# State recurrences regrouped as 32 channels by 4 states, their inputs multiplied by B with time on the partitions and turned back by TensorE

## The chip, the cores and the metric

The kernel runs on one core of a Trainium2 chip. The metric is the device time of one launch in microseconds. Five engines matter: TensorE (PE), VectorE (DVE), ScalarE (ACT), GpSimd (POOL) and SyncE (SP), whose queue issues most DMAs.

## The reference

The input is x with 8 rows of 1024 time steps of 128 values. A bidirectional Mamba block is followed by a mixture of 8 experts (two per token). For each direction the block computes, with 256 channels d and 16 states n:

```python
xp, z = split(layer_norm(x) @ W_in + b_in)         # 256 channels each
xp = silu(causal_conv(xp, taps=4))
dt, B, C = split(xp @ W_xproj)                     # 64, 16, 16 columns
delta = softplus(dt @ W_dt + b_dt)
h[t, d, n] = exp(delta[t, d] * A[d, n]) * h[t-1, d, n] + delta[t, d] * xp[t, d] * B[t, n]
y[t, d] = sum_n h[t, d, n] * C[t, n] + xp[t, d] * D[d]
out = x + (y * silu(z)) @ W_out + b_out
```

The second direction runs over time backwards. A gated sum of both directions and the residual give x3. The experts then work on the normalised x3. They are the same in both kernels.

## The kernel before, in words

`mamba` works through 8 rows, and each row in four units (`UNITS`): two directions, each in two chunks of 512 steps. A unit has 256 * 16 = 4096 recurrences, which are 32 groups (slots) of 128 partitions by 512 steps. A group is 8 channels by 16 states. There are 8 * 4 * 32 = 1024 slots. Rows 1 to 6 are a hardware loop. Each engine has its own program in a written order, and the engines wait for each other by semaphores.

For one slot s:

- PE spreads delta and u = delta * xp over the 16 states: `replicate_delta` (L1161, into PSUM tile `D`, 3 buffers) and `replicate_u` (L1171, into PSUM tile `U`, 2 buffers). It multiplies `stackD` and `stackU` by a matrix of ones and zeros, `sel`. The stacks hold a high and a low part of each value, split by ACT, DVE and POOL (L681, L686, L921, L464, L471) and moved to other partitions by 16 DMAs per unit.
- ACT makes the decay exp(A * delta) in place in `D` (`decay`, L696).
- DVE makes the input (`scan_input`, L931: `dbx` = `U` * `Brep`, where `Brep` holds B of every step on the partition of its state), and runs the recurrence (`scan`, L946: `hs` from `D` and `dbx`). In the first chunk of a direction the scan starts at zero; in the second it starts from `carry`.
- POOL takes two slots together (`two_groups`, L488: `hs` times `Crep`, 128x1024). In the first chunk of a direction it first copies the last step into `carry` (L484).
- PE sums over the states (`reduce`, L1183, four slots at a time, into `Y`). `hs` has 8 buffers, so scan s waits for the reduction that holds slot s-8.

Once per half unit DVE adds the skip term xp*D (L956) and the gate (L959). While unit u scans, the same engines prepare unit u+1: convolution products (L1102), tanh and silu, the softplus of delta on ACT, DVE (L909, L914) and POOL (L449), the product u (L457), the products for B and C, and z. Once per row come the layer norms (L840, L990, L996 and others on DVE).

The line numbers are those of the profile. The core of DVE's program per slot is:

```python
for n in inputs_made(s):
    scan_input(b, n)          # L931
scan(b, s)                    # L946
```

Of the kernel before, what the change touches and what calls it, by code (L numbers as in the profile page):

```python
# [23 lines left out]
F32 = mybir.dt.float32  # L24
# [12 lines left out]
CPG = P // NS  # L37
GPH = P // CPG
GROUPS = NH * GPH
# [3 lines left out]
HRING, XRING, DRING = 8, 8, 3  # L43
# [32 lines left out]
def group_of(g):  # L76


    half, j = divmod(g, GPH)
    tile, r = j % 4, j // 4  # L80
    jj = 4 * tile + r
    return half, jj, jj % 8, 2 * half + jj // 8, tile, r

SHIFT = GROUPS + 9
DECAY_BUFFER = [(s + SLOTS) % DRING if s < SHIFT else s % DRING for s in range(SLOTS)]


def decay_buffer(s):

    own = DECAY_BUFFER[s]
    return own, max(e for e in range(s - 2 * DRING, s) if DECAY_BUFFER[e % SLOTS] == own)

AHEAD = [0] * 14 + [1, 2, 3, 4, 4, 3, 2, 1] + [0] * 10


def inputs_made(s):

    return range(s + 1 + AHEAD[(s - 1) % GROUPS], s + 2 + AHEAD[s % GROUPS])


# [20 lines left out]
STACK_DMAS = 4 * 16  # L127
LOADS = 21 * 16
PREP_DVE = 39

# [5 lines left out]
def mamba(nc, ctx, ident, cols, mhalf, x, ln_w, ln_b, W_in, b_in, conv_w, conv_b, W_xproj, W_dt,  # L136
# [10 lines left out]

    rows = sb("rows", [P, P])
    sel = sb("sel", [P, 8, P], F32R)
    red = sb("red", [P, 4, 32])  # L150
# [8 lines left out]
    Wdtx = sb("Wdtx", [P, 2, NH, RANK])  # L159
    Wbc = sb("Wbc", [P, 2, NH, 2, P])  # L160
# [4 lines left out]
    halfD = sb("halfD", [P, 4])  # L165
    halfbg = sb("halfbg", [P, 1])
# [13 lines left out]
    Brep = sb("Brep", [P, 2, CH])  # L180
    Crep = sb("Crep", [P, 2, CH])
    dtT = sb("dtT", [RANK, CH])
# [14 lines left out]
    dbx = sb("dbx", [P, XRING, CH])  # L197
# [78 lines left out]
    reduced = sig("reduced", SLOTS // 4)
    yd_ready = sig("yd_ready", UNITS * NH)
# [23 lines left out]

    block = ctx.enter_context(nc.Block())
# [3 lines left out]
    def _(sp):  # L306
# [12 lines left out]
        load(rows[C_A:C_A + 2 * GROUPS, :], A_log.rearrange("d (g c) n -> (d g) (c n)", c=CPG))  # L319
# [20 lines left out]
        def stacks(b, u, half):  # L340


            sp.wait_ge(drep_ready.sem, drep_ready.at(b, GROUPS * (u - 1) + GPH * (half + 1)))
            sp.sem_inc(sp_ticks.sem, 1)
            sp.wait_ge(urep_ready.sem, urep_ready.at(b, GROUPS * (u - 1) + GPH * (half + 1)))
            sp.sem_inc(sp_ticks.sem, 1)
            k = NH * u + half + 1
            for hi, lo, hi_ready, lo_ready, made_lo, stack, signal in (
                    (dhi, dlo, dhi_ready, dlo_ready[half], u + 1, stackD, dstack_loaded[half]),
                    (uhi, ulo, uhi_ready, ulo_ready, k, stackU, ustack_loaded[half])):  # L350
                sp.wait_ge(hi_ready.sem, hi_ready.at(b, k))
                sp.sem_inc(sp_ticks.sem, 1)
                sp.wait_ge(lo_ready.sem, lo_ready.at(b, made_lo))
                sp.sem_inc(sp_ticks.sem, 1)
                for a in range(2):
                    for level, part in enumerate((hi, lo)):
                        sp.dma_start(stack[64 * level:64 * level + 64, 2 * half + a, :].bitcast(F32),
                                     part[64 * a:64 * a + 64, half, :].bitcast(F32)) \
                            .then_inc(signal.sem, 16)
# [4 lines left out]
        def store_x3(b):  # L364
            sp.wait_ge(x3_ready.sem, x3_ready.at(b, 1))
            sp.sem_inc(sp_ticks.sem, 1)
            sp.dma_start(dram_row(x3_rows, b), x3[:, :, :]).then_inc(x3_stored.sem, 16)
            sp.wait_ge(x3_stored.sem, x3_stored.at(b, 16))
            sp.sem_inc(sp_ticks.sem, 1)

        def row(b, next_row, last_end):
            for u in range(UNITS):
                stacks(b, u, 1)
                if u == 1 and next_row:
                    load_x(b + 1)
                if u == 2 and last_end:
                    load_residual(b - 1)
                if u < UNITS - 1:
                    stacks(b, u + 1, 0)
                elif next_row:  # L380
                    stacks(b + 1, 0, 0)
                if u == 3 and last_end:
                    store_x3(b - 1)

        stacks(0, 0, 0)
        row(0, True, False)
        with nc.sync.Fori(1, ROWS - 1) as b:
            row(b, True, True)
        row(ROWS - 1, False, True)
        load_residual(ROWS - 1)  # L390
        store_x3(ROWS - 1)

    @block.gpsimd
    def _(pool):
        nc.gpsimd.memset(ident[:, :], 0.0).then_inc(made["zeros_made"].sem, 1)
        nc.gpsimd.memset(sel_f, 0.0).then_inc(made["zeros_made"].sem, 1)
        nc.gpsimd.memset(red[:, :, :], 1.0).then_inc(made["zeros_made"].sem, 1)
# [3 lines left out]
        pool.wait_ge(made["zeros_made"].sem, 6)  # L401
# [3 lines left out]
        s4 = sel_f.rearrange("p k (d n) -> p k d n", n=NS)  # L405
        for i, base in enumerate((0, -64)):
            nc.gpsimd.affine_select(out=s4, in_=s4, compare_op=ALU.not_equal, fill=1.0, base=base,
                                    pattern=[[-CPG, 8], [-1, CPG], [0, NS]], channel_multiplier=1) \
                .then_inc(made["masks_made"].sem, 1)
            pool.wait_ge(made["masks_made"].sem, i + 1)  # L410
# [1643 lines left out]
```

## Time and profile before

| what | value |
|---|---|
| time, median of 3 runs | 2985.71 us (2981.59 to 2988.47) |
| profiled execution, its time | 2984.4 us |
| its span | 2982.6 us |
| mean granted TensorE clock | 0.875 of full speed |
| busy: PE, DVE, ACT, POOL | 75%, 87%, 52%, 67% |
| first scan starts | 71.1 us |
| last scan starts | 2355.7 us |

The span is the time between the first and the last instruction in the records. Busy shares are averages over the Mamba part (to about 2357 us) and the experts behind it.

### The profile page before, as it was taken

Reading aid. Unit: us, or ns where it says so; the run is one execution under the profiler, and the core shown is the slowest. Engines: PE = TensorE matmul, PEld = TensorE weight load, DVE = VectorE, ACT = ScalarE, POOL = GpSimd, SP = SyncE. Lnnn points to the kernel's source line nnn. Section 1 sums busy time; section 2 is a strip of 40 time slices with the busy share of each in tenths; the row PEclk is TensorE's granted clock in tenths of the full one; section 3 lists DMA queues with packets and bytes.
Section 4 is the critical chain, followed back from the end, with each engine's and each line's share of the span. In section 5 each row is a group of like instructions: output and inputs, shape, how many; then the busy total and the mean of one; then the engine's idle time right before and its main releaser. Section 6 shows DMA issues by size and latency. Waiting matters only on the chain. (4 is left out here: it accounts for less than half of the span.)

```text
span 2982.6 us, 35840 instructions
## 1 busy us (share of the span) xinstructions
PE 2246.6 (75%) x8313; PEld 1080.2 (36%) x8313; DVE 2582.1 (87%) x3968; ACT 1536.2 (52%) x2698; POOL 2010.7 (67%) x1538
## 2 busy tenths in 40 slices
PE   4878888788878787777788878878887732899940
PEld 2333333333333333333333323333332232799930
DVE  3999999999999999999999999999999664455753
ACT  4556555555555555555555655565555201456631
POOL 2867767767776676768676767676767337463776
PEclk9989898989998899899898989898988655899975
DMA  6111111111111111111111111111111045676842
GB/s 217 42 37 29 29 36 36 29 36 35 36 28 37 36 42 29 38 39 39 36 30 36 36 36 29 36 42 32 41 31 34 14 119 179 231 256 232 259 125 65
DMA packets 126367, 204.92 MB, mean 69 GB/s; under 512 B 18189, under 2 KB 60425, under 8 KB 125833
## 3 DMA queue, kind: packets, MB, share of 16 engines
q1 hardware_dynamic: 117704, 173.71, 20.7%
q0 software_dynamic: 8192, 16.79, 2.0%
q10 hardware_dynamic: 256, 12.06, 1.2%
q8 instruction: 74, 1.21, 0.2%
q14 instruction: 141, 1.15, 0.1%
HBM read 98.67 MB, written 48.78 MB: 49 GB/s over the span
## 5 line engine op out<-in xcount | busy, mean ns | idle before, releaser
L488 POOL TENSOR_TENSOR hs<-hs,Crep 128x1024 f32<-128x1024 f32 x512 | 1238.9, 2421 | 352.5 <-DVE hs L946 331.3
L696 ACT ACTIVATE D<-D,negA 128x512 f32<-128x512 f32 x1024 | 674.0, 660 | 768.0 <-PE D L1161 751.7
L1171 PE MATMUL U<-stackU,sel 128*128 128x512 f32 x1024 | 638.6, 628 | 138.8 <-DVE dbx L931 117.0
L1161 PE MATMUL D<-stackD,sel 128*128 128x512 f32 x1024 | 507.3, 495 | 301.4 <-DVE hs L946 298.7
L931 DVE TENSOR_TENSOR dbx<-U,Brep 128x512 f32<-128x512 f32 x1024 | 679.8, 671 | 36.4 <-PE U L1171 36.0
L946 DVE TENSOR_TENSOR_SCAN hs<-D,carry,dbx 128x512 f32<-128x512 f32 x512 | 650.0, 1273 | 18.5 <-PE Y L1183 18.2
L946 DVE TENSOR_TENSOR_SCAN hs<-D,dbx 128x512 f32<-128x512 f32 x512 | 618.5, 1211 | 5.1 <-PE Y L1183 4.4
L1171 PEld LDWEIGHTS U<-stackU,sel 128*128 128x128 f32 x1024 | 208.2, 203 | 698.5 <-DVE dbx L931 463.5
L1161 PEld LDWEIGHTS D<-stackD,sel 128*128 128x128 f32 x1024 | 210.7, 206 | 622.3 <-DVE hs L946 578.5
L1183 PE MATMUL Y<-hs,red 128*32 128x512 f32 x2048 | 312.2, 681 | 3.7 <-POOL hs L488 3.7
L1102 PE MATMUL W<-x2T,Wk 128*128 128x512 f32 x512 | 263.4, 619 | 5.0 <-DVE Wk L881 5.0
L2001 PEld LDWEIGHTS Ob<-wbuf,hT 128*128 128x128 f32 x1472 | 192.0, 191 | 17.7 <-issue 1.9
L2001 PE MATMUL Ob<-wbuf,hT 128*128 128x128 f32 x1472 | 193.6, 275 | 1.1 <-ACT hT L1679 1.1
L449 POOL TENSOR_TENSOR w1p<-ex,w1p 128x512 f32<-128x512 f32 x64 | 81.6, 1275 | 157.4 <-ACT w1p L668 153.8
L484 POOL COPY carry<-hs 128x2 f32<-128x2 f32 x256 | 63.6, 248 | 173.1 <-DVE hs L946 173.0
L1991 PE MATMUL Hb<-xhi,w1s 128*128 128x512 f32 x368 | 160.8, 438 | 0.0
L1581 POOL DMA_INDIRECT xg_scratch<-xln,slot x128 | 128.5, 1004 | 43.4 <-issue 36.0
L1607 POOL DMA_INDIRECT ya<-yg_scratch,slot x128 | 128.7, 1006 | 36.9 <-issue 36.9
L1860 DVE TENSOR_TENSOR Ob<-Ob,wbuf 128x512 f32<-128x512 f32 x46 | 32.1, 699 | 109.3 <-PE Ob L2001 109.3
L1102 PEld LDWEIGHTS W<-x2T,Wk 128*128 128x128 f32 x512 | 102.1, 201 | 56.1 <-issue 37.1
L681 ACT ACTIVATE dhi<-lg 128x512 fp32r<-128x512 f32 x64 | 40.3, 630 | 152.8 <-DVE lg L914 152.7
L1679 ACT ACTIVATE hT<-Hb,wbuf 128x512 f32<-128x512 f32 x184 | 116.1, 683 | 0.0
(202 smaller groups left out, 3194.1 us busy)
## 6 DMA issues: line engine op xcount, KB each, us to landing
w1s<-w1tab_scratch SPq DMA_DIRECT2D x46, 512.0 KB, 3.8
wbuf<-wtab_scratch SPq DMA_DIRECT2D x46, 450.0 KB, 4.5
stackD<-dhi SPq DMA_DIRECT2D x128, 128.0 KB, 2.3
stackD<-dlo SPq DMA_DIRECT2D x128, 128.0 KB, 2.4
stackU<-uhi SPq DMA_DIRECT2D x128, 128.0 KB, 2.3
stackU<-ulo SPq DMA_DIRECT2D x128, 128.0 KB, 2.4
xtile<-xg_scratch SPq DMA_DIRECT2D x46, 256.0 KB, 2.8
yg_scratch<-ytile SPq DMA_DIRECT2D x46, 256.0 KB, 2.4
```

Of the source, the lines that this page charges most:

```text
L488: nc.gpsimd.tensor_tensor(h, h, Crep[:, u % 2:u % 2 + 1, :].to_broadcast([P, 2, CH]), ALU.mult) \
L696: nc.scalar.activation(D[:, k, :], D[:, k, :], ACT.Exp, scale=negA[:, at:at + 1]) \
L931: nc.vector.tensor_tensor(dbx[:, s % XRING, :], U[:, s % 2, :], Brep[:, u % 2, :], ALU.mult) \
L946: nc.vector.tensor_tensor_scan(directed(hs[:, s % HRING, :], d), directed(D[:, decay_buffer(s)[0], :], d), directed(dbx[:, s % XRING, :], ...
L1102: product = nc.tensor.matmul(W[:, half, :], Wk[:, d, k, P * half:P * half + P], x2T[:, at:at + CH], start=(k == 0), stop=(k == TAPS - 1))
L1161: nc.tensor.matmul(D[:, to, :], sel[:, k, :], stackD[:, q, :], start=True, stop=True) \
L1171: nc.tensor.matmul(U[:, s % 2, :], sel[:, k, :], stackU[:, q, :], start=True, stop=True) \
L1183: last = nc.tensor.matmul(Y[32 * tile:32 * tile + 32, :], red[:, r, :], hs[:, s % HRING, :], start=(r == 0), stop=(r == 3))
L1581: nc.gpsimd.indirect_dma_start(out=xg[b], out_offset=bass.IndirectOffsetOnAxis(slot[:, b, k, t:t + 1], 0), in_=xln[:, b, t, :], in_offset= ...
L1607: nc.gpsimd.indirect_dma_start(out=ya[:, c % NF, k, j, :], out_offset=None, in_=yg[b], in_offset=bass.IndirectOffsetOnAxis(slot[:, b, k, t ...
L1991: last = nc.tensor.matmul(Hb[:, n % HB, :], w, xx[:, g % 2, :], start=(m == 0), stop=(m == 2))
L2001: last = nc.tensor.matmul(Ob[:, q, j, :], hT[:, n % HB, P * j:P * j + P], wbuf[:, k, E_W2 + DM * f:E_W2 + DM * f + DM], start=(f == 0 and ...
```

## The change

A group is now 32 channels by 4 states. A unit still has 32 slots, in four rounds (`ROUNDS`) of 8, and a round has one set of four states.

- delta is stored to DRAM by a DMA per half and read back four times, so that it lies on all four blocks of 32 partitions in SBUF (`Drep`). All four rounds use it. `decay` reads `Drep` and writes `da` in SBUF.
- C is also stored to DRAM and spread by 16 DMAs per unit (`Crep`).
- u is turned by PE so that time lies on the partitions (`turn_u`), and ACT takes it to SBUF (`uT`). There B[t, n] is one number per partition. `times_b` multiplies 256 channels of 128 steps by it: 64 such operations per unit of 128x256 (8 runs of 32), of which ACT does 32 and DVE 32 (`TD` = 2 of 4 states on DVE). `turn_back` turns the result `uB` by four transposes per slot into PSUM tile `bb` (4 buffers).
- `scan` reads `da` and `bb`. `scan_input`, both `replicate` functions, the stacks and the splits into high and low are gone.
- The skip term is a matmul with a diagonal matrix (`skip`), so DVE's L956 is gone. B and C come from one product with dt (`product_dbl`).
- The whole schedule is written anew as a clock: `step(b, s)` on each engine says what is done at which slot relative to a unit's start.

```diff
+        def spread_delta(b, u, half):
+            sp.wait_ge(d_stored[half].sem, d_stored[half].at(b, 16 * (u + 1)))
...
+            sp.wait_ge(da_ready.sem, da_ready.at(b, GROUPS * u - 4 + 4 * half))
...
+            for n in range(4):
+                sp.dma_start(Drep[32 * n:32 * n + 32, 4 * half:4 * half + 4, :],
+                             dR[half].rearrange("(q d) t -> d q t", q=4)).then_inc(drep_loaded[half].sem, 16)
...
-        def scan_input(b, s):
-
-            u, g = divmod(s, GROUPS)
-            dve.wait_ge(urep_ready.sem, urep_ready.at(b, s + 1))
-            dve.wait_ge(h_ready.sem, h_ready.at(b, s + 1 - XRING))
-            if g == 0:
-                dve.wait_ge(b_ready.sem, b_ready.at(b, u + 1))
-            nc.vector.tensor_tensor(dbx[:, s % XRING, :], U[:, s % 2, :], Brep[:, u % 2, :], ALU.mult) \
-                .then_inc(dbx_ready.sem, 1)
+        def times_b(b, u, r, k):
+
+            t, n = divmod(k, TD)
+            n += 4 - TD
+            if k == 0:
+                dve.wait_ge(ut_ready.sem, ut_ready.at(b, NH * (u + 1)))
+                dve.wait_ge(bt_ready.sem, bt_ready.at(b, u + 1))
+                dve.wait_ge(b_made.sem, b_made.at(b, GROUPS * u + RSLOTS * (r - 1)))
+            nc.vector.tensor_scalar(uB[:, r % 2, t, :, 32 * n:32 * n + 32],
+                                    uT[:, u % 2, t, :].rearrange("p (g c) -> p g c", c=32),
+                                    BT[:, u % 2, t, 4 * r + n:4 * r + n + 1], None, ALU.mult).then_inc(ubd_ready.sem, 1)
...
-            nc.vector.tensor_tensor_scan(directed(hs[:, s % HRING, :], d), directed(D[:, decay_buffer(s)[0], :], d),
-                                         directed(dbx[:, s % XRING, :], d), initial, ALU.mult, ALU.add) \
+            nc.vector.tensor_tensor_scan(directed(hs[:, s % HRING, :], d), directed(da[:, s % DEEP, :], d),
+                                         directed(bb[:, s % DEEP, :], d), initial, ALU.mult, ALU.add) \
...
+        def step(b, s, before, after):
+            unit, whole, slot = clock(b, s, before, after)
+            if 0 <= s < SLOTS:
+                scan(b, s)
+            for r in range(ROUNDS):
+                for i in range(4):
+                    if at := unit(RSLOTS * r - 8 + i):
+                        for k in range(TD * i, TD * (i + 1)):
+                            times_b(*at, r, k)
```

On ACT, `decay(s + 2)` stands at step s, and `times_b` at six of every eight steps. The new function on PE, which stands at step s for slot s + 2, is:

```diff
+        def turn_back(b, s):
+
+            u, g = divmod(s, GROUPS)
+            r, k = divmod(g, RSLOTS)
+            if k == 0:
+                pe.wait_ge(uba_ready.sem, uba_ready.at(b, 4 * (4 - TD) * (ROUNDS * u + r + 1)))
+                pe.wait_ge(ubd_ready.sem, ubd_ready.at(b, 4 * TD * (ROUNDS * u + r + 1)))
+            pe.wait_ge(h_ready.sem, h_ready.at(b, s - DEEP + 1))
+            for t in range(4):
+                last = nc.tensor.transpose(bb[:, s % DEEP, P * t:P * t + P], uB[:, r % 2, t, k, :], ident[:, :])
+            last.then_inc(b_made.sem, 1)
```

First place: DVE, some slots inside a unit of the first row. In before every scan (printed as a scalar_tensor_tensor of `hs`) has a `dbx` beside it.

```order
L931 TENSOR_TENSOR dbx<-U,Brep 128x512
L946 SCALAR_TENSOR_TENSOR hs<-D,dbx 128x512
L931 TENSOR_TENSOR dbx<-U,Brep 128x512
L946 SCALAR_TENSOR_TENSOR hs<-D,dbx 128x512
L914 TENSOR_TENSOR lg<-lg,w1p 128x512
```

Now the same engine over one round, from the first of the four slots that carry `times_b` (L871) to the next such slot:

```order
L887 SCALAR_TENSOR_TENSOR hs<-da,bb 128x512
L871 TENSOR_SCALAR uB<-uT,BT 128x8x32 x2
L887 SCALAR_TENSOR_TENSOR hs<-da,bb 128x512
L871 TENSOR_SCALAR uB<-uT,BT 128x8x32 x2
L887 SCALAR_TENSOR_TENSOR hs<-da,bb 128x512
L871 TENSOR_SCALAR uB<-uT,BT 128x8x32 x2
L887 SCALAR_TENSOR_TENSOR hs<-da,bb 128x512
L871 TENSOR_SCALAR uB<-uT,BT 128x8x32 x2
L887 SCALAR_TENSOR_TENSOR hs<-da,bb 128x512 x5
L871 TENSOR_SCALAR uB<-uT,BT 128x8x32 x2
```

One 128x512 operation per slot has become four pairs of 128x256 ones per round of eight slots, and slots five to eight have the scan alone.

Second place: PE, in before around the product of C and z of the first row, then now around the convolution products. `bb` is the turned-back input of a slot.

```order
L1171 MATMUL U<-stackU,sel 128x512
L1161 MATMUL D<-stackD,sel 128x512
L1198 MATMUL W<-ident,xt 128x128 x4
L1161 MATMUL D<-stackD,sel 128x512
L1183 MATMUL Y<-hs,red 32x512 x4
```

```order
L1082 MATMUL bb<-ident,uB 128x128 x4
L1027 MATMUL W<-x2T,Wk 128x512
L1082 MATMUL bb<-ident,uB 128x128 x4
L1027 MATMUL W<-x2T,Wk 128x512 x2
L1082 MATMUL bb<-ident,uB 128x128 x4
L1027 MATMUL W<-x2T,Wk 128x512
L1082 MATMUL bb<-ident,uB 128x128 x4
L1099 MATMUL Y<-hs,red 32x512 x4
```

Two matmuls of 512 columns per slot have become four transposes of 128; the reduction still stands once in four slots.

## Rows read from the trace of the kernel before

**Rows 1.** The page: the span.

```profile
span 2982.6 us, 35840 instructions
```

**Rows 2.** The scans' line: ns min/median/max, first and last start in us.

```profile
L946 DVE TENSOR_TENSOR_SCAN hs<-D,dbx x512: 1196/1211/1225, 71.1 to 2285.7; 128x512 f32<-128x512 f32 x171
L946 DVE TENSOR_TENSOR_SCAN hs<-D,carry,dbx x512: 1256/1273/1284, 135.1 to 2355.7; 128x512 f32<-128x512 f32 x171
```

**Rows 3.** Timeline at 1043 us, DVE and POOL: start us, us, operation.

```profile
1043.52 1.27 DVE L946 TENSOR_TENSOR_SCAN hs<-D,carry,dbx 128x512 f32<-128x512 f32 x1
1044.71 0.67 DVE L931 TENSOR_TENSOR dbx<-U,Brep 128x512 f32<-128x512 f32 x1
1045.29 1.27 DVE L946 TENSOR_TENSOR_SCAN hs<-D,carry,dbx 128x512 f32<-128x512 f32 x1
...
1044.87 2.37 POOL L488 TENSOR_TENSOR hs<-hs,Crep 128x1024 f32<-128x1024 f32 x1 [2.55 <-DVE hs L946]
```

**Rows 4.** Groups of DVE: busy us, mean ns | idle before us and releaser.

```profile
L931 DVE TENSOR_TENSOR dbx<-U,Brep 128x512 f32<-128x512 f32 x1024 | 679.8, 671 | 36.4 <-PE U L1171 36.0
L956 DVE SCALAR_TENSOR_TENSOR Y<-xp,halfD,Y 128x512 f32<-128x512 f32 x64 | 46.6, 728 | 4.4 <-PE Y L1183 4.4
```

**Rows 5.** Groups of DVE whose shapes are nearest to times_b.

```profile
L878 DVE TENSOR_SCALAR Wz<-hs,cols 128x256 f32<-128x256 f32 x2 | 0.7, 354 | 0.1
L1769 DVE TENSOR_TENSOR pick<-flts,topf 128x256 f32<-128x256 f32 x4 | 1.5, 422 | 0.1
```

**Rows 6.** A tensor_scalar under a POOL product: its line, then timeline at 1450 us.

```profile
L990 DVE TENSOR_SCALAR tok<-tok,mvG,rsG x64: 311/336/840, 579.9 to 2392.5; 128x128 f32<-128x128 f32 x64
...
1448.86 2.36 POOL L488 TENSOR_TENSOR hs<-hs,Crep 128x1024 f32<-128x1024 f32 x1 [2.29 <-DVE hs L946]
1450.47 0.84 DVE L990 TENSOR_SCALAR tok<-tok,mvG,rsG 128x128 f32<-128x128 f32 x1
```

**Rows 7.** Timeline at 1480 us: a DVE sum between two POOL operations.

```profile
1479.34 2.36 POOL L488 TENSOR_TENSOR hs<-hs,Crep 128x1024 f32<-128x1024 f32 x1 [2.55 <-DVE hs L946]
1480.95 1.83 DVE L996 TENSOR_TENSOR x<-tok,x 128x1024 f32<-128x1024 f32 x1
1481.66 2.25 POOL L471 TENSOR_TENSOR ulo<-u,uhi 128x512 fp32r<-128x512 f32 x1
```

**Rows 8.** Behind the Mamba part: a small POOL operation under consecutive tensor_scalars.

```profile
2406.32 1.08 DVE L1740 TENSOR_SCALAR xln<-x3c,mv,rs 128x128 f32<-128x128 f32 x4
...
2406.60 0.35 POOL L1569 TENSOR_SCALAR rs<-mv 128x4 f32<-128x4 f32 x1 [1.28 <-DVE mv L1733]
...
L1569 POOL TENSOR_SCALAR rs<-mv x16: 189/193/346, 2402.7 to 2527.1; 128x4 f32<-128x4 f32 x16
```

**Rows 9.** Lines of POOL.

```profile
L488 POOL TENSOR_TENSOR hs<-hs,Crep x512: 2337/2365/3442, 74.5 to 2357.1; 128x1024 f32<-128x1024 f32 x171
L484 POOL COPY carry<-hs x256: 175/186/1192, 74.2 to 2287.1; 128x2 f32<-128x2 f32 x128
```

**Rows 10.** Timeline of PE at 1130 us; 512 columns have two records each.

```profile
1129.34 1.07 PE L1183 MATMUL Y<-hs,red 128*32 128x512 f32 x8
1130.34 1.09 PE L1081 MATMUL W<-ident,a 128*128 128x128 f32 x8
...
1134.39 1.88 PE L1102 MATMUL W<-x2T,Wk 128*128 128x512 f32 x4
```

**Rows 11.** A group of ACT.

```profile
L573 ACT ACTIVATE Wdtx<-hs 128x256 f32<-128x256 f32 x1 | 0.4, 400 | 0.0
```

**Rows 12.** TensorE's clock: stretches (us; busy; PEclk; DMA share; GB/s), then a transpose line.

```profile
1200.00:1480.00 280.00, 224.29 (x718) 89.85 (x718) 271.29 (x343) 157.44 (x241) 197.69 (x135) 0.93 0.14 32
2300.00:2500.00 200.00, 95.40 (x312) 55.28 (x311) 126.82 (x457) 31.38 (x56) 95.92 (x92) 0.58 0.29 90
L1955 PE MATMUL Tx<-ident,xln x64: 421/421/478, 2405.3 to 2530.5; 128*128 128x128 f32 x64
```

**Rows 13.** A DMA issue of the page: KB each, median us to landing.

```profile
w1s<-w1tab_scratch SPq DMA_DIRECT2D x46, 512.0 KB, 3.8
```

More of the change, by code:

```diff
@@ L42 @@
 PAD = TAPS - 1
-HRING, XRING, DRING = 8, 8, 3
+HRING = 8
 LAG = 4
@@ L536, in _, with step @@
-        rstds_in(0)
-        for half in range(NH):
-            softplus_residue(0, 0, half)
-        make_u(0, 0, 0)
-        low_u(0, 0, 0)
-        row(0, True, False)
-        with nc.gpsimd.Fori(1, ROWS - 1) as b:
-            row(b, True, True)
-        row(ROWS - 1, False, True)
-        for c in range(NCH):
-            sum_directions(ROWS - 1, c)
-        rstds_gated(ROWS - 1)
+        def step(b, s, before, after):
+            unit, whole, slot = clock(b, s, before, after)
+            for half in range(NH):
+                if at := unit(-21 + half):
+                    softplus_residue(*at, half)
+                if at := unit(-18 + 2 * half):
+                    make_u(*at, half)
+            for c in range(NCH):
+                if (row := whole(147 + GROUPS * c)) is not None:
+                    sum_directions(row, c)
+            if (row := whole(-71)) is not None:
+                rstds_in(row)
+            if (row := whole(223)) is not None:
+                rstds_gated(row)
+            if 0 <= s < SLOTS and s % 2 == 1:
+                two_groups(b, s - 1)
@@ L550, in _ @@
+        for s in range(FIRST, SLOTS):
+            step(0, s, False, True)
+        with nc.gpsimd.Fori(1, ROWS - 1) as b:
+            for s in range(SLOTS):
+                step(b, s, True, True)
+        for s in range(SLOTS + LAST):
+            step(ROWS - 1, s, True, False)
     @block.scalar
@@ L1067, in _ @@
+        for s in range(FIRST, SLOTS):
+            step(0, s, False, True)
+        with nc.vector.Fori(1, ROWS - 1) as b:
+            for s in range(SLOTS):
+                step(b, s, True, True)
+        for s in range(SLOTS + LAST):
+            step(ROWS - 1, s, True, False)
     @block.tensor
@@ new lines, in product_delta, with turn_u @@
+            nc.tensor.matmul(W[:, half, :], Wdt[:, d, P * half:P * half + P], dbl[0:RANK, :],
+                             start=True, stop=True).then_inc(dp_mm.sem, 1)
+        def turn_u(b, u, half):
+            pe.wait_ge(u_ready.sem, u_ready.at(b, NH * u + half + 1))
+            pe.wait_ge(sz_ready.sem, sz_ready.at(b, u + 1))
+            for t in range(4):
+                last = nc.tensor.transpose(W[:, half, P * t:P * t + P], u2[:, half, P * t:P * t + P], ident[:, :])
+            last.then_inc(ut_mm.sem, 1)
```

925 lines of the change are left out of this document (396 added, 529 removed).

## The prediction

> **What bounds the kernel now.** I read the lines of the scans first. The first scan starts at 71.1 us and the last ends at 2355.7 + 1.27 = 2357.0 us [rows 2], so 32 units take 2285.9 us, 71.4 us each. What stands outside is 71.1 us ahead and 2982.6 - 2357.0 = 625.6 us behind [rows 1], the experts mostly, which the change leaves alone. The timeline then shows what a slot costs DVE. A scan starts at 1043.52, the `dbx` product at 1044.71 and the next scan at 1045.29 [rows 3]: 1.19 us from start to start for a scan with carry, 0.58 us for the product, since an operation starts some 0.08 us before the record of the one ahead ends. A scan from zero is 0.06 us shorter [rows 2], thus 1.13 us. 32 scans and products make 32 * (1.16 + 0.58) = 55.7 us of the 71.4. The other 15.7 us are also almost all DVE work. DVE is the bound, and only what DVE does or waits for counts.
>
> **The change on DVE, without new waits.** It removes 32 products, 32 * 0.58 = 18.6 us per unit, and the waits ahead of them, 36.4 / 32 = 1.1 us [rows 4]. It removes the skip term, 46.6 / 32 = 1.5 us [rows 4], and one 128x512 subtraction of the low part, about 0.6 us by the same start-to-start step as `dbx`. It adds 32 `times_b`. The nearest row is a tensor_scalar of 128x256 from SBUF to SBUF with one scalar per partition, 354 ns [rows 5], so 0.27 us from start to start, 8.6 us in all. Its bounds are 0.23 us (the 128x128 ones at 311 ns [rows 6]) and 0.34 us (a tensor_tensor of that size, 422 ns [rows 5]). A unit is then 71.4 - 18.6 - 1.1 - 1.5 - 0.6 + 8.6 = 58.2 us. The scan still reads one operand in PSUM and one in SBUF, so I keep its price.
>
> **The wait that it adds.** A tensor_scalar is not a product with PSUM. At 1450.47 us one of 128x128 starts while a POOL product, started at 1448.86, has 0.75 us left. It takes 0.84 us where the median is 0.336, and ends 0.09 us after the POOL one [rows 6]. The reverse is there too: DVE's sum starts at 1480.95 under a POOL product that ends at 1481.70, and ends at 1482.78. The POOL operation that starts at 1481.66 takes 2.25 us and ends at 1483.91, so it stood until DVE was through [rows 7]. So each waits for the other's whole operation. The `dbx` product with its PSUM operand never paid this: 671 ns on average [rows 4]. The change thus puts 32 operations per unit in which DVE must find POOL idle, in 16 pairs, and POOL's own product takes 2.36 us [rows 9] and starts 0.08 us after the record of every second scan ends [rows 3]. Behind a waiting `times_b` stands the next scan, and behind that all else.
>
> I follow one round of eight slots with carried scans, from the end of the last scan of the round before at 0. POOL's product for its pair runs from 0.1 to 2.4. The first scan ends at 1.2, and its pair of `times_b` waits until 2.4: about 1.1 us, since 0.1 us of the start overlaps. The second scan releases POOL at its end, but the first `times_b` of its pair starts 0.16 us sooner and goes ahead. POOL then stands behind it. The question is who comes next. The small POOL operation behind the Mamba part answers: a POOL operation of 193 ns took 346 ns under consecutive tensor_scalars [rows 8], so it got in after one of them, not after all. Here the one that gets in takes 2.36 us, and the second `times_b` waits about 2.3 us. The third pair then finds POOL idle, the fourth is as the second. Sum 1.1 + 2.3 + 2.3 = 5.7 us per round, 22.8 us per unit.
>
> In a unit with scans from zero POOL first makes a copy of 186 ns [rows 9]. The copy gets in between the two, the product comes after both, and the price moves to the pairs at the first and third slot. POOL needs 0.26 + 2.36 us per two slots there, DVE only 2.26 in the four slots without `times_b`, so POOL falls behind and the first pair waits 1.8 us, the third 1.1 us: 2.9 us per round, 11.6 us per unit. The mean of both is 17.2 us.
>
> Other engines. PE makes four transposes per slot, 128 per unit, at 1.09 us for eight: 17.4 us. With 20 products of 512 columns at 0.94 us (18.8) and the unchanged 32 reductions at 1.07 us for four (8.6) its unit has some 45 us [rows 10], 1.4 us per slot and under 1.6 with the skip term's two, against DVE's 2.2. ACT gets 32 `times_b` at 0.40 us [rows 11] in place of seven copies of 512 columns; its busy share of 52% in the table leaves room. It has a burst of two table loads and three softplus steps in four slots, which the lead of two slots just covers. The delta spread moves 1 MB per half; 512 KB land in 3.8 us [rows 13], so some 6 to 8 us, in a window of eight slots (over 15 us). If it came later, `decay` would stop DVE. For the convolution products that stand with reductions on PE in slots without `times_b`, and for ACT's burst, I take 1.5 us per unit (bounds 0 and 4).
>
> **Sum.** A unit is 58.2 + 17.2 + 1.5 = 76.9 us, and 32 are 2461 us. Ahead of the first scan I add 6 us for the DRAM round trip and the turned u. The execution would be 71.1 + 6 + 2461 + 625.6 = 3164 us of span. The profiled execution took 1.8 us over its span (2984.4 to 2982.6), and the median is 1.3 us above it. That gives 3167 us.
>
> A rule of the Trainium skill bears on the price of `times_b`: VectorE: DVE Perf Modes, § Mode 2x_2P, says that a single-source fp32 operation between SBUF tiles runs two elements per cycle when the outermost dimensions of both sides are even, which is so for eight runs of 32. By that rule the price is the 0.27 us taken, and without it nearer the 0.34 us of the bound, 2.2 us more per unit. The trace agrees for a flat shape: 354 ns against the 422 ns of a tensor_tensor [rows 5]. A pattern of eight runs is in no row.
>
> **Rivals.**
>
> 1. *The second `times_b` goes ahead of POOL* (chance 0.20). Then in carried units POOL is only put off by 0.4 us, and the waits are 1.1 + 1.2 us per round, 9.2 us per unit; the mean with 11.6 is 10.4. A unit is 70.1 us: 2243 + 706, about 2949 us. For it: DVE's next operation starts before the one ahead ends. Against it: the POOL operation of 346 ns [rows 8]. Break-even with before is a wait of 11.5 us per unit, 0.7 us per pair.
> 2. *No wait at all* (0.22): the eight runs are written at one element per cycle, like a tensor_tensor, and such operations with one SBUF input do not meet POOL, as `dbx` did not. A unit is 58.2 + 2.2 + 1.5 = 61.9 us; 1981 + 706 is 2687 us, and with POOL's 16 products and more (16 * 2.36 = 38 us in a unit, and its other work) and PE nearer as bounds up to 2760. For it: no row has this pattern. Against it: the flat ones are fast.
> 3. *TensorE's clock falls* (0.05). Transposes of 128 columns take the place of 512-column products, and 17 of some 45 us of PE's unit are then transposes. In the stretch where PE had little beside transposes the granted clock was 0.58 of full, against 0.93 in the Mamba part, and a transpose took 421 ns [rows 12]. At 1.2 GHz PE's unit would about double, to 88 us or so, and bound: 2816 + 706 is 3522 us. TensorE: Matmul & The Clock Gate, Part 4, says that transposes do not count as a busy PE for the clock; by that rule this rival would be likelier. No row shows transposes mixed with products in this share. Against it: the reductions and products stay, and PE has slack of a third.
>
> The forecast case, *waits in full*, has 0.50 and its own range is 3080 to 3260 us. Some 0.03 is left for others, such as a late delta.
>
> **How the numbers follow.** A measurement of this kernel tells 0.2%, 6 us, from no change. Case 2 is all faster, rival 1 with its spread of 50 us is faster in 0.14 of its 0.20 and same in 0.03; that gives 0.37 faster, with 0.01 of the rest, 0.03 same, 0.60 slower. The range from 2690 to 3275 holds nearly all of the forecast case, rival 1, and half of rival 2, about 0.80.
>
> **What would show it.** `times_b` of about 350 ns at their shortest with a mean near 850 (17.2 us over 32), the longest near 2.6 us, in carried units at the second of a pair behind an odd slot. POOL's product mean above 2.42 us. Scans unchanged. PE idle more, clock near 0.9. Scans waiting for `da` or `bb` under 1.5 us per unit. I am wrong if `times_b` has a mean below 450 ns (rival 2), if both of a pair are short behind odd slots (rival 1), or if PE's clock is near one half.

## The result and the profile after

| | before | changed |
|---|---|---|
| median | 2983.69 us (4 runs) | 3013.81 us (3008.83 to 3016.32, 4 runs) |
| ratio, 95% interval | | 1.0093 (1.0077 to 1.0109) |
| span of the profiled execution | 2982.6 us | 3014.4 us |
| first scan starts | 71.1 us | 73.6 us |
| one of 32 units | 71.4 us | 72.5 us |

The change costs 30 us, 0.9%. The forecast was 3167 us: the right sign and six times the size. The first scan starts at 73.6 us and the last ends at 2393.2 + 1.27 = 2394.5 us, so a unit takes 2320.9 / 32 = 72.5 us, where the forecast had 76.9. Behind it lie 619.9 us. The page after (busy us, share of the span, instructions):

```profile
span 3014.4 us, 41175 instructions
PE 2118.0 (70%) x10777; PEld 1228.6 (41%) x10777; DVE 2563.2 (85%) x3872; ACT 1895.4 (63%) x3624; POOL 1898.7 (63%) x1436
```

The groups of DVE's operations, and POOL's product (busy us, mean ns | idle before and releasers). L871 is `times_b` and answers to the `dbx` row of [rows 4], L887 is the scan, L860 the second softplus sum:

```profile
L871 DVE TENSOR_SCALAR uB<-uT,BT 128x256 f32<-128x256 f32 x1024 | 723.3, 747 | 3.1 <-ACT uT L645 3.1
L887 DVE TENSOR_TENSOR_SCAN hs<-da,carry,bb 128x512 f32<-128x512 f32 x512 | 639.2, 1265 | 23.5 <-PE Y L1099 23.3
L887 DVE TENSOR_TENSOR_SCAN hs<-da,bb 128x512 f32<-128x512 f32 x512 | 608.4, 1205 | 90.3 <-PE Y L1099 70.2 <-issue 15.6 <-ACT da L668 3.6
L860 DVE TENSOR_TENSOR lg<-lg,w1p 128x512 f32<-128x512 f32 x64 | 88.0, 1376 | 2.2 <-POOL w1p L444 1.3
...
L471 POOL TENSOR_TENSOR hs<-hs,Crep 128x1024 f32<-128x1024 f32 x512 | 1221.9, 2389 | 454.1 <-DVE hs L887 430.3 <-POOL carry L467 2.1
```

and the lines of the same operations (ns min/median/max, first and last start), which answer to [rows 2, 9]:

```profile
L871 DVE TENSOR_SCALAR uB<-uT,BT x1024: 318/342/2491, 67.3 to 2376.9; 128x256 f32<-128x256 f32 x171
L887 DVE TENSOR_TENSOR_SCAN hs<-da,bb x512: 1178/1207/1224, 73.6 to 2327.2; 128x512 f32<-128x512 f32 x171
L887 DVE TENSOR_TENSOR_SCAN hs<-da,carry,bb x512: 1239/1268/1283, 137.6 to 2393.2; 128x512 f32<-128x512 f32 x171
```

A `times_b` at its median takes 342 ns, at its mean 747, at its longest 2491. The difference of mean and median, 0.405 us, is taken as the wait: 32 * 0.405 = 13.0 us per unit. The scans cost what they did. The timeline of DVE and POOL in a carried unit shows where the wait is:

```profile
867.94 1.27 DVE L887 TENSOR_TENSOR_SCAN hs<-da,carry,bb 128x512 f32<-128x512 f32 x1
869.13 2.73 DVE L871 TENSOR_SCALAR uB<-uT,BT 128x256 f32<-128x256 f32 x2
869.37 2.34 POOL L471 TENSOR_TENSOR hs<-hs,Crep 128x1024 f32<-128x1024 f32 x1 [1.50 <-DVE hs L887]
...
872.98 1.27 DVE L887 TENSOR_TENSOR_SCAN hs<-da,carry,bb 128x512 f32<-128x512 f32 x1
874.17 0.58 DVE L871 TENSOR_SCALAR uB<-uT,BT 128x256 f32<-128x256 f32 x2
874.67 1.27 DVE L887 TENSOR_TENSOR_SCAN hs<-da,carry,bb 128x512 f32<-128x512 f32 x1
875.87 2.70 DVE L871 TENSOR_SCALAR uB<-uT,BT 128x256 f32<-128x256 f32 x2
876.02 2.39 POOL L471 TENSOR_TENSOR hs<-hs,Crep 128x1024 f32<-128x1024 f32 x1 [4.31 <-DVE hs L887]
```

The pair of 869.13 stands behind an odd slot. Its first operation goes ahead, POOL's product gets in between, and the pair takes 2.73 us where that of 874.17, with POOL idle, takes 0.58. The pair of 875.87 is the fourth of the round and pays again.

The time from each DVE operation's start to the next one's, summed over all records of each line between the first and the last scan, gives this account of a unit in us. Idle is the part in which DVE stood without a record. The rows are the largest terms and not all of a unit.

| | before | changed | short POOL, changed | short POOL, before | reduction first |
|---|---|---|---|---|---|
| scans | 37.2 | 37.1 | 37.3 | 37.2 | 37.2 |
| `dbx` or `times_b` | 19.0 | 21.3 | 8.3 | 19.0 | 21.5 |
| softplus sums | 5.1 | 4.5 | 2.6 | 2.2 | 4.5 |
| idle ahead of `dbx` and scans | 1.8 | 3.6 | 5.2 | 2.0 | 2.2 |
| unit | 71.4 | 72.5 | 60.0 | 68.5 | 71.7 |

The last three columns are experiments below.

### The profile page after: what moved, and what is told of

Same layout as the page of the kernel before. It is cut to its first block and busy times, and to the rows that moved or that the text cites. A ratio compares the mean times of both kernels' runs of the same rounds, so it can differ in the third digit from the quotient of the medians.

```text
span 3014.4 us, 41175 instructions
## 1 busy us (share of the span) xinstructions
PE 2118.0 (70%) x10777; PEld 1228.6 (41%) x10777; DVE 2563.2 (85%) x3872; ACT 1895.4 (63%) x3624; POOL 1898.7 (63%) x1436
## 5 line engine op out<-in xcount | busy, mean ns | idle before, releaser
L668 ACT ACTIVATE da<-Drep,negA 128x512 f32<-128x512 f32 x1024 | 733.2, 716 | 417.3 <-DVE hs L887 414.1
L1082 PE MATMUL bb<-ident,uB 128*128 128x128 f32 x4096 | 726.3, 311 | 250.2 <-DVE hs L887 247.5
L1082 PEld LDWEIGHTS bb<-ident,uB 128*128 128x128 f32 x4096 | 527.5, 158 | 870.5 <-DVE hs L887 512.1
L871 DVE TENSOR_SCALAR uB<-uT,BT 128x256 f32<-128x256 f32 x1024 | 723.3, 747 | 3.1 <-ACT uT L645 3.1
L887 DVE TENSOR_TENSOR_SCAN hs<-da,bb 128x512 f32<-128x512 f32 x512 | 608.4, 1205 | 90.3 <-PE Y L1099 70.2
L887 DVE TENSOR_TENSOR_SCAN hs<-da,carry,bb 128x512 f32<-128x512 f32 x512 | 639.2, 1265 | 23.5 <-PE Y L1099 23.3
L655 ACT ACTIVATE uB<-uT,BT 128x256 f32<-128x256 f32 x1024 | 482.6, 496 | 0.0
L1045 PE MATMUL W<-xp,Wdbc 128*96 128x512 f32 x128 | 91.6, 805 | 149.2 <-DVE xp L843 149.2
L1039 PE MATMUL W<-x2T,Wz 128*128 128x512 f32 x128 | 94.3, 829 | 106.7 <-ACT fbT L676 106.7
L1070 PE MATMUL W<-ident,u 128*128 128x128 f32 x256 | 49.6, 326 | 105.7 <-DVE sz L849 54.4
```

Source lines behind the costliest of these rows:

```text
L655: nc.scalar.activation(uB[:, r % 2, t, :, 32 * n:32 * n + 32], uT[:, u % 2, t, :].rearrange("p (g c) -> p g c", c=32), ACT.Copy, scale=BT[ ...
L668: nc.scalar.activation(da[:, s % DEEP, :], Drep[:, k, :], ACT.Exp, scale=negA[:, at:at + 1]) \
L871: nc.vector.tensor_scalar(uB[:, r % 2, t, :, 32 * n:32 * n + 32], uT[:, u % 2, t, :].rearrange("p (g c) -> p g c", c=32), BT[:, u % 2, t, ...
L887: nc.vector.tensor_tensor_scan(directed(hs[:, s % HRING, :], d), directed(da[:, s % DEEP, :], d), directed(bb[:, s % DEEP, :], d), initial ...
L1082: last = nc.tensor.transpose(bb[:, s % DEEP, P * t:P * t + P], uB[:, r % 2, t, k, :], ident[:, :])
```

## The experiments

**The wait on POOL.** In both kernels POOL's product by C was cut to 8 of 512 steps. In the changed one:

```diff
-            nc.gpsimd.tensor_tensor(h, h, Crep[:, r:r + 1, :].to_broadcast([P, 2, CH]), ALU.mult) \
+            nc.gpsimd.tensor_tensor(h[:, :, 0:8], h[:, :, 0:8], Crep[:, r:r + 1, 0:8].to_broadcast([P, 2, 8]), ALU.mult) \
```

> POOL multiplies only 8 of the 512 steps of each pair of slots by C (the rest of y is summed without C). Everything else stays. Theory: the 13.0 us of waiting in times_b per unit go, and with them those of the stalls on PE's reductions that come from a late POOL product (of 3.5 us per unit). A unit is 57 to 60 us: 2570 us (2520 to 2650), times_b all near 340 ns. Rival (the long times_b are something else, ACT's reads of uT or DMA traffic): the mean of times_b stays above 600 ns and the time above 2900 us.

Measured: 2611.31 us (2604.43 to 2616.87), ratio to before 0.8745 (0.8719 to 0.8771). The line of `times_b` there, and the group of the softplus sum:

```profile
L871 DVE TENSOR_SCALAR uB<-uT,BT x1024: 318/340/693, 67.6 to 1978.2; 128x256 f32<-128x256 f32 x171
...
L860 DVE TENSOR_TENSOR lg<-lg,w1p 128x512 f32<-128x512 f32 x64 | 51.5, 806 | 1.3 <-POOL w1p L444 1.3
```

No `times_b` is above 0.69 us, and the 13.0 us per unit are gone. The median is unchanged, so the long ones are waits for POOL's product. The time came out 41 us above my 2570 and inside its range. The idle time ahead of the scans didn't fall with POOL's work: it rose to 5.2 us.

The same cut in the kernel before:

> The kernel before with the same cut as the run of the changed one with a short POOL product: POOL multiplies only 8 of the 512 steps by C (the rest of y is summed without C). Theory: the dbx product with its PSUM operand never waits for POOL, so only the few SBUF-to-SBUF operations gain: the two softplus sums (5.1 us per unit in before, 2.2 us in the changed kernel without POOL), and the stalls behind late products: 3 to 4 us per unit, 2870 us (2840 to 2900). Rival (DVE's products with PSUM pay POOL too, in a way that the durations hide): below 2800 us, with dbx below 600 ns.

Measured: 2887.76 us (2885.49 to 2891.11), ratio 0.9679 (0.9658 to 0.9700). The groups of `dbx` and of the sum:

```profile
L931 DVE TENSOR_TENSOR dbx<-U,Brep 128x512 f32<-128x512 f32 x1024 | 684.2, 676 | 41.4 <-PE U L1171 40.9
...
L914 DVE TENSOR_TENSOR lg<-lg,w1p 128x512 f32<-128x512 f32 x64 | 44.1, 690 | 0.0
```

`dbx` stays at 676 ns against 671 [rows 4], so an operation with one operand in PSUM paid nothing. The gain of 2.9 us per unit is that of the sums, which read and write SBUF. With POOL's product out of the way the change gains 2887.8 - 2611.3 = 276 us, 9.6%. With it, it loses 30.

**Where the pairs stand.** All eight `times_b` of a round in one bunch, behind the scan of slot 0 of eight, or of slot 1:

```diff
-                for i in range(4):
-                    if at := unit(RSLOTS * r - 8 + i):
-                        for k in range(TD * i, TD * (i + 1)):
-                            times_b(*at, r, k)
+                if at := unit(RSLOTS * r - 8):        # second kernel: - 7
+                    for k in range(4 * TD):
+                        times_b(*at, r, k)
```

> All eight times_b of a round stand behind the scan of slot 0 of eight (an even slot), in place of two behind each of four scans. Theory (DVE and POOL shut each other out for a whole operation, and POOL gets in between two tensor_scalars only where it has been released): in carried units POOL is in the last 1.1 us of its product at that place, so one wait of about 1.0 us per round, 4 us per unit; with carry copies POOL runs late and the wait is 1.0 to 2.3 us, 4 to 9 us per unit. Mean 5 to 6.5 against the 13.0 us of the changed kernel. A unit falls from 72.5 to about 65.5 us: 2790 us (2740 to 2850), mean of times_b near 520 ns. Rival (the price hangs on how long both engines are busy and not on the place): 3014 us within 10. Rival 2 (the gain is given back as stalls at the scans of slots 4 and 8 of a unit, which wait for PE): 2850 to 2950 us with idle time ahead of the scans above 5 us per unit.

> As the run before, but behind the scan of slot 1 of eight (an odd slot, which releases POOL's product). Theory: the first times_b goes ahead, POOL gets in behind it with its whole 2.37 us, the other six or seven wait once. 2.1 to 2.5 us per round, 8.5 to 10 us per unit in place of 13.0: 2905 us (2870 to 2940), and the longest times_b of each bunch is its second (third where there is a carry copy), near 2.4 us. Rival (a run of ready tensor_scalars isn't broken by POOL): no times_b above 0.5 us in carried units, and 2700 to 2760 us. Rival (place is nothing): 3014 us.

Measured: 2885.50 us (ratio 0.9664, 0.9642 to 0.9687) behind the even slot and 2992.95 us (1.0034, 1.0020 to 1.0048) behind the odd one. The groups of the first:

```profile
L887 DVE TENSOR_TENSOR_SCAN hs<-da,carry,bb 128x512 f32<-128x512 f32 x512 | 628.0, 1261 | 91.1 <-PE Y L1098 81.3 <-POOL carry L467 5.7 <-issue 3.2
L887 DVE TENSOR_TENSOR_SCAN hs<-da,bb 128x512 f32<-128x512 f32 x512 | 599.6, 1203 | 141.4 <-PE Y L1098 93.1 <-ACT da L668 25.4 <-issue 21.2
L871 DVE TENSOR_SCALAR uB<-uT,BT 128x256 f32<-128x256 f32 x1024 | 403.8, 464 | 3.1 <-ACT uT L645 3.1
```

and of the second:

```profile
L871 DVE TENSOR_SCALAR uB<-uT,BT 128x256 f32<-128x256 f32 x1024 | 591.3, 647 | 3.1 <-ACT uT L645 3.1
```

The waits moved with the place as the theory says. Behind the even slot they are 32 * (0.464 - 0.342) = 3.9 us per unit, below the 5 to 6.5 expected. Behind the odd one they are 32 * (0.647 - 0.341) = 9.8 us (expected 8.5 to 10), the second of a bunch is the long one in carried units (median 2.45 us) and the third where a carry copy comes first (2.51 us). So a row of ready tensor_scalars is broken once by each POOL operation that waits. Both times were some 90 us above the expectation and outside its range. Most of it went into the idle time ahead of the scans: 7.3 and 5.7 us per unit against 3.6. My second rival for the first run was right.

**Fewer on DVE.** `TD` = 0 leaves all to ACT; `TD` = 1 leaves one state of four on DVE.

```diff
-TD = 2
+TD = 0        # second kernel: TD = 1
```

> All 64 times_b of a unit are ACT's (eleven or so per step in six of eight steps), none is DVE's. DVE's unit falls by 21.3 us to 51, ACT's busy time rises by 32 * 0.496 = 15.9 us to about 64.5 us. Theory: ACT is the bound, a unit 65 to 68 us, 2806 us (2740 to 2900), the scans wait for ACT (da or through PE bb). Rival: ACT's bursts (softplus, tables) no longer fit, decay comes late in every round: above 2950 us.

> One of four states on DVE in place of two (16 times_b per unit on DVE, one behind each of the four scans; ACT does 48). Theory: the single one behind an odd slot goes ahead of POOL and doesn't wait; the one behind an even slot meets the last 1.0 us of POOL's product. Waits of about 2 us per round, 8 us per unit, DVE's times_b 12 us per unit in place of 21.3: a unit of 63 us if no stall grows, 2713 us (2690 to 2790); median of the odd ones 0.33 us, of the even ones 1.2 to 1.5. Rival (each times_b pays the same 0.4 us on average as now): 16 * 0.67 = 10.7 us per unit, with odd and even alike. Rival 2 (ACT with 56.6 us per unit stops the scans): above 2800 us.

`TD` = 0: 2730.19 us, ratio 0.9147 (0.9129 to 0.9166), 10 us below the range expected. A stretch of it (us; busy of PE, PEld, DVE, ACT, POOL; PEclk; DMA share; GB/s):

```profile
400.00:1900.00 1500.00, 1180.51 (x6060) 622.39 (x6059) 1155.25 (x1234) 1470.97 (x2865) 1103.86 (x731) 0.90 0.26 64
```

ACT is busy 98% of it and a unit is 63.5 us: ACT bounds.

`TD` = 1: 2790.44 us, ratio 0.9345 (0.9328 to 0.9361), just above the range of 2690 to 2790 that I expected. The timeline in a unit with carry copies:

```profile
1011.36 1.21 DVE L887 TENSOR_TENSOR_SCAN hs<-da,bb 128x512 f32<-128x512 f32 x1
1012.49 0.33 DVE L871 TENSOR_SCALAR uB<-uT,BT 128x256 f32<-128x256 f32 x1
1012.74 1.21 DVE L887 TENSOR_TENSOR_SCAN hs<-da,bb 128x512 f32<-128x512 f32 x1
...
1013.00 2.36 POOL L471 TENSOR_TENSOR hs<-hs,Crep 128x1024 f32<-128x1024 f32 x1
1013.87 1.65 DVE L871 TENSOR_SCALAR uB<-uT,BT 128x256 f32<-128x256 f32 x1
```

The one at 1012.49 stands alone behind an odd slot, goes ahead of POOL and takes 0.33 us. The next, at 1013.87 behind an even slot, waits for the end of POOL's product at 1015.36. In the records the medians by slot are 0.32 us at slots 1 and 3 and 1.66 or 1.27 us at slot 2 (with and without copies). The DVE time of `times_b` is 10.0 us per unit (expected 12). The idle time rose to 6.7 us, and the 2713 us held only if it did not grow. ACT's own `times_b` take no part in the waits for POOL, as their group in the changed kernel and in the one with the short product shows:

```profile
L655 ACT ACTIVATE uB<-uT,BT 128x256 f32<-128x256 f32 x1024 | 482.6, 496 | 0.0
L655 ACT ACTIVATE uB<-uT,BT 128x256 f32<-128x256 f32 x1024 | 483.5, 497 | 0.0
```

**The idle time ahead of scans.** In the changed kernel it is 114 us in all, by the records two thirds of it at slots 4 and 8 of a unit. The chain behind one of these waits:

```profile
1092.64 0.67 DVE L843 SCALAR_TENSOR_TENSOR xp<-th,W 128x512 f32<-128x512 f32 x1
...
1093.36 2.02 PE L1045 MATMUL W<-xp,Wdbc 128*96 128x512 f32 x2 [4.51 <-DVE xp L843]
...
1095.17 1.06 PE L1082 MATMUL bb<-ident,uB 128*128 128x128 f32 x4
...
1096.03 1.91 PE L1089 MATMUL Y<-xp,diagD 128*128 128x512 f32 x2
...
1097.87 1.25 PE L1099 MATMUL Y<-hs,red 128*32 128x512 f32 x8
...
1099.30 2.33 DVE L887 TENSOR_TENSOR_SCAN hs<-da,bb 128x512 f32<-128x512 f32 x2 [2.71 <-PE Y L1099]
```

PE waits in order for DVE's silu, then does the product, the transposes, the skip term and at last the reduction that frees `hs` for the scan. All of these are slow here. The other product of this unit, ahead of the wait, and the granted clock in stretches before, in and after this chain (us; busy of PE, PEld, DVE, ACT, POOL; PEclk; DMA share; GB/s):

```profile
1086.96 1.02 PE L1045 MATMUL W<-xp,Wdbc 128*96 128x512 f32 x2
...
1086.00:1091.00 5.00, 2.85 (x18) 1.59 (x14) 4.32 (x4) 2.80 (x6) 4.07 (x2) 1.00 0.44 97
1092.00:1098.00 6.00, 4.64 (x12) 1.94 (x16) 4.58 (x9) 3.26 (x8) 4.03 (x3) 0.50 0.14 34
1099.00:1104.00 5.00, 5.00 (x32) 3.24 (x29) 4.70 (x5) 2.63 (x6) 2.19 (x3) 1.00 0.00 0
```

So the clock went to its lower level of 1.2 GHz while PE stood waiting, the product took 2.02 us in place of 1.02, and by 1099 us the clock was back at 2.4 GHz. The long wait of PE thus costs its own length and slower work behind it. How much of the 114 us is due to the clock was not taken apart. One edit puts the reduction first in PE's step:

```diff
+            for m in range(RSLOTS):
+                if at := unit(LAG + 3 + 4 * m):
+                    reduce(at[0], RSLOTS * at[1] + m)
             if at := slot(-2):
                 turn_back(*at)
             for half in range(NH):
                 if at := unit(3 + 4 * half):
                     skip(*at, half)
-            for m in range(RSLOTS):
-                if at := unit(LAG + 3 + 4 * m):
-                    reduce(at[0], RSLOTS * at[1] + m)
```

> One edit to the changed kernel: in each step of PE the reduction stands first, ahead of the four transposes of turn_back and of the skip matmul. Theory: DVE's 3.5 us of idle time per unit come at the scans of slots 4 and 8, which need the hs buffers of the reduction that PE does in the step before, behind the transposes (0.66 us) and the skip term (1.0 us). With the reduction first each of these two waits shrinks by up to 1.7 us: idle ahead of the scans 1.0 to 2.0 us per unit, total 2945 to 2975 us if nothing is given back. Rival 1 (POOL is what is late, PE only passes it on): 3014 us within 10, idle unchanged. Rival 2 (the idle time only covered waits for POOL): idle falls, but the mean of times_b rises from 747 to about 800 ns, and the time stays.

Measured: 2993.47 us (2990.74 to 2996.26, 11 runs), ratio 1.0025 (1.0016 to 1.0034), so 20 us less than the changed kernel, where 40 to 70 were expected if nothing was given back. The scans' groups:

```profile
L887 DVE TENSOR_TENSOR_SCAN hs<-da,carry,bb 128x512 f32<-128x512 f32 x512 | 637.8, 1264 | 1.9 <-PE Y L1099 1.9
L887 DVE TENSOR_TENSOR_SCAN hs<-da,bb 128x512 f32<-128x512 f32 x512 | 610.5, 1207 | 67.7 <-PE Y L1099 36.9 <-issue 22.8 <-PE bb L1082 7.0
```

Idle falls from 113.8 to 69.6 us, 1.4 per unit, and about half of that stays as gain. The mean of `times_b` rose by 5 ns only, 0.2 us per unit, so my second rival explains little of the rest.

**One round.** By the records the `times_b` of the four rounds of a carried unit wait 5.9, 4.5, 5.2 and 2.5 us. In the last one POOL does other work, the constants of the input norm. The changed kernel there:

```profile
1074.67 1.25 DVE L887 TENSOR_TENSOR_SCAN hs<-da,carry,bb 128x512 f32<-128x512 f32 x1
...
1075.23 1.65 POOL L423 TENSOR_TENSOR rsA<-rsA,mhalf 128x8 f32<-128x8 f32 x1
1075.84 0.59 DVE L871 TENSOR_SCALAR uB<-uT,BT 128x256 f32<-128x256 f32 x2
```

The edit moves that work by six slots:

```diff
-            if (row := whole(-71)) is not None:
+            if (row := whole(-65)) is not None:
                 rstds_in(row)
```

> One edit to the changed kernel: POOL makes the constants of the input layer norm (ten small operations, 6 us, once per row) at slot -65 of the row in place of -71, so in slot 31 of the unit and not in slots 25 to 30. In the changed kernel the times_b of slots 24 to 27 wait 2.5 us in carried units, where the other three rounds wait 4.5 to 5.9, and at slot 25 and at slot 27 7 of 16 units have a second times_b that doesn't wait at all. Theory: this is since POOL's product is held up behind those small operations in 8 of the 16 units. With them moved, the second times_b of slot 25 is long (2.4 us) in all or nearly all of the 16, that of slot 27 too, and the wait of this round rises to 4.5 to 5.5 us; the time rises by 0 to 30 us, since 8 units have up to 4 us more and what is moved may cost less at its new place. Rival (the round is cheap for another reason, DVE's own extra work in these slots): the short ones stay at 7 of 16.

The same place in that kernel:

```profile
1070.77 1.25 DVE L887 TENSOR_TENSOR_SCAN hs<-da,carry,bb 128x512 f32<-128x512 f32 x1
1071.94 2.70 DVE L871 TENSOR_SCALAR uB<-uT,BT 128x256 f32<-128x256 f32 x2
...
1072.10 2.39 POOL L471 TENSOR_TENSOR hs<-hs,Crep 128x1024 f32<-128x1024 f32 x1 [3.54 <-DVE hs L887]
```

The short ones at slots 25 and 27 fell from 7 of 15 to none (the last carried unit has no such round, so 15 and not the 16 of the expectation), and the round waits 4.4 us, just under the 4.5 to 5.5 expected. The time is 3014.31 us (ratio 1.0104, 1.0083 to 1.0125), as that of the changed kernel: 1.1 us per unit more in `times_b`, 1.3 less idle. So POOL's constants are what made this round cheap, and what `times_b` waits more there the scans idle less.

**Putting it together.** Three more kernels have `TD` = 1 and the reduction first. With a bunch of four behind slot 0:

> One of four states on DVE, its four times_b in one bunch behind the scan of slot 0 of eight, and PE's reduction first. Theory: one wait of about 1 us per round, DVE's times_b 4.2 + 4 to 5 us per unit, idle ahead of scans 3 to 6 us: a unit of 58 to 62 us, 2615 us (2550 to 2680). Rival (ACT's 56.6 us of work with its bursts, or POOL, take over): 2700 us and more.

2785.63 us (0.9327, 0.9311 to 0.9343): the time of the rival. A `times_b` has a mean of 633 ns there and the scans idle 6.7 us per unit. Which engine stands behind that was not followed up. With `TD` = 0:

> No times_b on DVE, and PE's reduction first. In the run without the second edit DVE idles 11.8 us per unit ahead of scans, 222 of 377 us in all behind PE's reductions. Theory: those shrink by 1.7 us at slots 4 and 8 and a little elsewhere, 2 to 4 us per unit until ACT (about 60 us of work in 63.5) bounds: 2640 us (2600 to 2690). Rival (ACT is the bound already): 2720 to 2735 us.

2731.94 us (0.9146, 0.9132 to 0.9161): the rival again, ACT is busy 98%. With the four singly behind odd slots (`- 9 + 2 * i` in place of `- 8 + i`):

> One of four states on DVE; its four times_b of a round stand singly behind odd slots (7, 1, 3, 5), where each goes just ahead of POOL's product; PE's reduction first. Theory: no waits in times_b, 0.25 us each, 4 us per unit against 10.0 with slots 0 to 3; POOL is put off by 0.26 us per pair. A unit falls from 65.4 us to 59 to 62: 2630 us (2580 to 2690), mean of times_b below 400 ns. Rival (the idle time ahead of the scans takes the gain, since ACT, PE or POOL is late then): 2700 us or more, with idle above 9 us per unit.

2677.47 us (2673.20 to 2681.24), ratio 0.8973 (0.8950 to 0.8996), the fastest of the kernels that leave nothing out. Its groups:

```profile
L887 DVE TENSOR_TENSOR_SCAN hs<-da,carry,bb 128x512 f32<-128x512 f32 x512 | 635.8, 1265 | 55.0 <-PE Y L1099 21.8 <-PE bb L1082 17.2 <-issue 15.6
L887 DVE TENSOR_TENSOR_SCAN hs<-da,bb 128x512 f32<-128x512 f32 x512 | 603.4, 1205 | 106.1 <-issue 28.0 <-ACT da L668 27.7 <-PE Y L1099 27.2
L871 DVE TENSOR_SCALAR uB<-uT,BT 128x256 f32<-128x256 f32 x512 | 260.6, 510 | 3.1 <-ACT uT L645 3.1
```

The waits are not all gone: a mean of 510 ns against a median of 328, 2.9 us per unit, so the expectation of below 400 ns was missed; where POOL runs late, a product is still under way at an odd slot. The kernel holds three edits. `TD` = 1 alone is worth 223 us and the reduction first alone 20, so the odd slots would have some 93 us of the 336, an estimate: no run has them by themselves. The last kernel moves a product and the steps that follow it one step later on top:

> As the run before, and the second product for dt, B and C one step later on PE, so that PE doesn't stand waiting for DVE's silu in the step ahead of the transposes and the reduction of slot 4; the steps that follow it (copy, turn of B, first delta product) one later too. Theory: the idle ahead of slots 4 to 8 falls by 1 to 2 us per unit against the run before, 30 to 60 us. Rival (the lead of two slots covers it already, or the chain for softplus comes late now): the same within 10 us, or slower.

2691.59 us (0.9025, 0.9003 to 0.9047), 14 us slower. The rival holds. Which of the steps behind the product came late was not followed up.

## Why the prediction was off

- **DVE is the bound, scans keep their price:** right. Scans are 1207 and 1268 ns at the median, and DVE's busy share is 85%.
- **`times_b` costs 0.27 us from start to start:** right, 0.26. The Trainium skill, VectorE: DVE Perf Modes, § Mode 2x_2P, holds for the pattern of eight runs too: 342 ns against the flat 354 of [rows 5].
- **Each waits for the other's whole operation, and POOL gets in between two ready ones:** right, by the short product and the two bunches. Rivals 1 and 2 fall with it: in carried units the second of a pair behind slot 1 has a median of 2.46 us. My sign that POOL's product would have a mean above 2.42 us was wrong; it is 2.389. A product held up by a `times_b` starts later (869.37, where the scan ended at 869.21) and takes no longer.
- **The size of that wait, 17.2 us per unit: this is the step that failed.** It is 13.0. In carried units 22.8 was taken and 18.1 came, in the others 11.6 and 8.5. I followed one round in which POOL does nothing but its products and took it four times. The round at the start of a carried unit does cost 5.9 us (forecast 5.7). The rounds in which POOL does other work cost 2.5 to 5.2, since its product then starts away from the second scan's end, and the experiment on the norm's constants shows this for the last round: 2.5 us with them, 4.4 without. For the second and third round, and for the units with copies, where the forecast was too high by 3.1 us, it is argued from the same records and not tried. A full entry costs 2.46 - 0.34 = 2.12 us, where I took 2.3.
- **Other stalls, 1.5 us:** the idle time ahead of scans was 0.7 us before and was to be 2.2; it is 3.6. Most of it stands at PE's reduction, behind a wait for the silu, the transposes and the skip term, and not at the convolution products or ACT's burst. All that is not this wait is 72.53 - 12.96 = 59.6 us, forecast 59.7. That these agree is partly luck: the stalls were 1.4 us more than forecast, and smaller terms together about as much less (the softplus sums lost 0.6 us, the products taken away were 19.0 and not 18.6 us, `times_b` costs 8.3 and not 8.6).
- **ACT's `times_b` at 0.40 us:** it is 0.496, 3 us per unit more. ACT is busy 63% and not the bound, so this cost nothing here; with `TD` = 0 it would count.
- **Start and end:** 73.6 us to the first scan (77.1), 619.9 behind the last (625.6).

The span was forecast as 3164 and is 3014.4 us. Of these 150 us the wait has 32 * 4.2 = 134, start and end 9, the rest is rounding and the other terms. The wait's error is 6% of a unit, but the forecast was the small difference of 21.8 us of gain and 27.3 of cost, so the same error is most of its loss of 5.5 us per unit. With 13.0 in place of 17.2 the same sum gives 3032 us.

- **TensorE's clock:** rival 3, PE at 1.2 GHz throughout and the bound, didn't come. The clock did fall, though. The stretch from 400 to 1900 us of before, of the changed kernel and of the fastest variant, which has the same transposes per unit:

```profile
400.00:1900.00 1500.00, 1204.47 (x3809) 477.54 (x3808) 1455.70 (x1814) 842.25 (x1280) 1064.47 (x710) 0.91 0.15 35
...
400.00:1900.00 1500.00, 1105.43 (x5321) 563.21 (x5321) 1431.53 (x1738) 1062.47 (x1865) 985.39 (x647) 0.85 0.24 58
...
400.00:1900.00 1500.00, 1188.51 (x6217) 630.90 (x6218) 1348.03 (x1648) 1368.50 (x2564) 1144.96 (x756) 0.92 0.26 66
```

With two levels a mean of 0.91 is, by estimate, 18% of the time at the lower one, and 0.85 is 30%. In the third kernel PE is busier, 1188 us against 1105, and it is 16% with as many transposes per unit. That points to PE's waits, as at 1092 us, and not to the transposes. The Trainium skill, TensorE: Matmul & The Clock Gate, Part 4: PE-mode transpose, says that transposes don't count as a busy PE in the same way. Here, with products among them, the granted clock did not stay low: its mean is 0.85. The reason that the prediction gave for this rival was also a misreading. In its stretch at 0.58 PE did much beside transposes: they are 14.4 of its 95.4 us there, and PE stood idle for half of it. Their group in before, from 2300 to 2500 us:

```profile
L1955 PE MATMUL Tx<-ident,xln 128*128 128x128 f32 x52 | 14.4, 434 | 73.2 <-DVE xln L1740 73.2
```

## What to carry to other kernels

Before an operation that reads and writes SBUF takes the place of one with a PSUM operand on VectorE, look at what GpSimd has running at that place: here such operations took 10.7 us per unit less by their own duration and 13.0 us more by their place. Where such work has to stay, put one operation just ahead of GpSimd's release and not two in a row behind it, and give the rest to an engine that doesn't take part, here ScalarE. When a wait is summed over a loop body, follow each round with what else the other engine does in it, and not the steady one times the count.

## What the runs showed that I had not expected

- A waiting POOL operation gets in after exactly one ready tensor_scalar: in carried units, in bunches of eight behind an odd slot, the second took 2.45 us at the median and the six behind it 0.34. Where a copy of 0.19 us came first, the third did. In the third round of the units with copies, where POOL has one operation more waiting, several of a bunch are long.
- After a wait of 4.5 us PE's product of 512 columns took 2.02 us for two records (1093.36 above) at a granted clock of 0.50, where it takes 1.02 at 1.00 (1086.96). One long wait of PE thus makes the work behind it slower too, which is part of the 2.7 us at slot 4.
- Taking a wait of one engine away gave back less than it measured, twice: 9.1 us less in `times_b` with the even bunch became 4.0 us per unit, and 1.4 us less idle with the reduction first became 0.8.
